# First stage of an eight-core audio-tower kernel: the projection bias as a 128-row product, low parts by accumulating loads out of SBUF, no first-row table, and other orders of loads and matmuls

## The chip, the cores and the metric

The kernel runs on all 8 cores of one Trainium2 chip, the same program on each, with four of the 32 sequences per core and no traffic between the cores. The time is the device time of the slowest core in microseconds (us). A core has five engines with a queue each: TensorE (PE, matmuls; PEld is its weight load), VectorE (DVE), ScalarE (ACT), GpSimd (POOL) and SyncE (SP, which here only issues DMAs). They are tied together by semaphores alone: the program is written by hand, engine by engine, and each engine runs its list in the order in which it is written.

## The reference

For each sequence `x` (375 x 128), with the sizes of this kernel:

```python
tau = sigmoid((x[:, -1] @ W.T + b) / 10 - 3)            # one decay per channel
h = conv(x, normalised powers of tau, 128 taps)          # -> 248 x 128
z = layernorm(h)                                          # over the 128 channels
u = silu(z @ Wu.T + bu); v = silu(z @ Wv.T + bv)          # 128 -> 384 each
a = rpe_net(lags)                                         # 3 layers of 128, then 384
o = irfft(rfft(v) * rfft(a))                              # long convolution over time
h = h + (u * o) @ Wo.T + bo
h = h + moe(layernorm(h))                                 # 8 experts, top 2, 128 -> 512 -> 128
```

The projections are computed in a split form: an operand is rounded to a high part (type fp32r) and the rest is its low part, and three products (high by high, low by high, high by low) stand for one fp32 product.

## The kernel before, in words

Four sequences make two groups of two (`t` = 0, 1; `TOK` = 496 tokens each, in four chunks of 124). The first stage, roughly the first 31 us of the trace, runs two threads of work through all engines at once.

The first thread is the position net: `net_mean`, `net_layer`, `net_bias` on PE, `net_rms_row` and `net_in` on ACT, `net_scale_row` on DVE; then `net_last`, `net_last_bias`, `net_last_scale`, a normalisation on DVE (`t_ss`, `t_rms`, `t_scale`, `t_g`), `fold` (two sums into `t_fold`), `lag_spectrum` (PE, needs the table `lag_table`), and `spectrum` (four products of the split g with the split output weights `wr_hi`, `wr_lo`).

The second thread is the tokens: DVE scans the convolution (`conv_start`, `conv_rest`, `conv_out` write `ht`), PE centres it (`centred`), ACT squares (`norm_in`) and keeps it (`norm_keep`), PE takes the variance (`variance`), ACT the root (`norm_rms`), DVE refines the reciprocal (`norm_rstd`) and lays it on a diagonal (`norm_spread`, line 1144), PE spreads it over the partitions (`spread_rstd`), DVE multiplies (`norm_xn`), ACT and DVE split the result (`norm_hi`, `norm_lo`, giving `hl1`). Then `v_chunk` (three matmuls of 384 columns each, lines 579 to 581) and `u_chunk` (`split_product`, lines 453 to 455) project it with `uv_hi`, `uv_lo`.

The bias of both projections rides in the weights. The centred tokens have a channel sum of zero, so channel 0 can be given away: `uv` comes from the host with its row 0 replaced by the bias, `uv_first` holds the former row 0 repeated under every other row, POOL subtracts one from the other (line 351), and channel 0 of the normed tokens is set to 1 by a scale and a bias column in `norm_keep` and by a `spread_mat` with one zero column and an extra row. ACT then rounds `uv_sb` to `uv_hi`, and POOL subtracts for the low part (line 363), as it does for `wr_lo` (line 361).

What follows is the same before and after the change: `forward(0)` (12 matmuls), the second group's `v_chunk`s, six `u_chunk`s, and from there `forward(b)`, products on DVE, `y_high` on ACT, `low_y` and `low_eo` on POOL, `inverse` on PE; at about 69 us the experts start, which fill PE to the end.

PE's order in the first stage is written out by hand, with `keep_busy(n)` (n idle matmuls of 128 columns) where it would stand still:

```python
            centred(1)
            keep_busy(3)
            net_last_scale()
            keep_busy(6)
            spread_rstd(0)
            keep_busy(3, 4, ident)
            variance(1)
            lag_spectrum(0)
            lag_spectrum(1)
            for k in range(GROUPS):
                v_chunk(k)
            spread_rstd(1)
```

Of the kernel before, what the change touches and what calls it, by code (L numbers as in the profile page):

```python
# [14 lines left out]
P = 128  # L15
# [28 lines left out]
C_END = C_BG + NE  # L44
R_BL, R_BR, R_END = 0, 3 * P, 3 * P + CH
# [3 lines left out]
def build(nc, x, start, lagw, uv, uv_first, wo, rows, w1, w2, lag_dft, fwd_parts, inv_parts, out):  # L49
    comb_dram = nc.dram_tensor("comb_dram", [T, NE * GROUPS, HALF], F32).ap()  # L50

    with ExitStack() as ctx:
# [18 lines left out]
        spread = [sb(f"spread{t}", [HALF + 1, GROUPS, HALF]) for t in range(T)]  # L71
# [31 lines left out]
        uv_first_sb = fb("uv_first_sb", [P, UV])  # L103
# [9 lines left out]
        rs1_v, rs1_y, rs1_t = (fb(n, [HALF, GROUPS]) for n in ("rs1_v", "rs1_y", "rs1_t"))  # L113
# [8 lines left out]
        wr_hi, wr_lo = (fb(n, [P, LAGS], F32R)[:, 0:CH] for n in ("wr_hi", "wr_lo"))  # L122
# [25 lines left out]
        def second_weights(half):  # L148
# [20 lines left out]
        hl1 = [mb(f"hl1{t}", [P, 2, TOK], F32R) for t in range(T)]  # L169
        mid.close()  # L170
# [24 lines left out]
        uv_in, uv_first_in = sem("uv_in"), sem("uv_first_in")  # L195
# [7 lines left out]
        uv_less, uv_hi_done, uv_lo_done, gate_done = (  # L203
            sem(n) for n in ("uv_less", "uv_hi_done", "uv_lo_done", "gate_done"))
# [111 lines left out]
        def _(pool):  # L316
# [5 lines left out]
            pool.memset(keep_col[:], 1.0).then_inc(consts, 1)  # L322
            pool.memset(first_col[:], 0.0).then_inc(consts, 1)
            pool.memset(spread_mat[:], 1.0).then_inc(consts, 1)
            pool.memset(ones[:], 1.0).then_inc(consts, 1)
            for t in range(T):
                pool.memset(spread[t][:], 1.0).then_inc(consts, 1)
            pool.wait_ge(consts, 7 + T)
# [23 lines left out]
            pool.wait_ge(start_in, 16)  # L352
            pool.tensor_copy(gate_hl[:, 0], start_sb[:, C_WG:C_WG + NE]).then_inc(gate_done, 1)
# [96 lines left out]
        def _(pe):  # L450
# [100 lines left out]
            def spectrum(m):  # L551
# [982 lines left out]
```

## Time and profile before

| | us |
|---|---|
| median of 3 runs (173.28 to 173.57) | 173.5 |
| the profiled execution, device time | 172.72 |
| its span, first to last instruction, slowest core | 171.0 |
| spans of the eight cores | 170.5 to 171.0 |
| PE, DVE, ACT, POOL busy in the span | 160.9, 134.7, 124.9, 75.5 |

The profile is of one execution, on core 7. Of its device time 1.72 us lie outside the span. Granted TensorE clock is 0.994 to 0.999 on all cores. PE is busy for 94% of the span, but that share holds idle matmuls too, and it is an average over stages with different limits.

### The profile page before, as it was taken

What the parts mean: (1) busy time and instruction counts of PE and PEld (TensorE: products, weight loads), DVE (VectorE), ACT (ScalarE), POOL (GpSimd) and SP (SyncE); (2) the same over time, 40 slices, a digit from 0 to 9 for tenths busy, and PEclk for the clock granted to TensorE, in tenths of its full rate; (3) what the DMA queues carried; (4) which work ended last, traced back from release to release, by engine and by line L of the source; (5) the groups of instructions that cost most, each with busy time, mean ns of one, the idle gap of its engine ahead of it and who ended that gap; (6) DMA issues with size and microseconds to landing.
All of it is one profiled execution on the core that took longest, in us unless ns stands there. A gap on an engine that the chain in (4) does not pass through costs nothing.

```text
span 171.0 us, 2581 instructions; the slowest of 8 cores (170.5 to 171.0 us)
## 1 busy us (share of the span) xinstructions
PE 160.9 (94%) x818; PEld 131.3 (77%) x818; DVE 134.7 (79%) x267; ACT 124.9 (73%) x226; POOL 75.5 (44%) x74
## 2 busy tenths in 40 slices
PE   7799999999987999999999999899999999999981
PEld 7346888989975688988876878678888878888870
DVE  7999989899999998474693855969887686676783
ACT  3556359999987456686883878677888888888840
POOL 7406700466578665600187084443034222443193
PEclk9999999999999999999999999999999999999998
DMA  5899940099216789543840000000005740000001
GB/s 64 288 273 243 229 126 30 6 244 296 58 14 108 123 169 285 84 83 58 253 171 0 0 0 2 0 0 0 4 4 83 257 197 4 2 0 0 0 0 59
DMA packets 4703, 16.31 MB, mean 95 GB/s; under 512 B 605, under 2 KB 1117, under 8 KB 4434
## 3 DMA queue, kind: packets, MB, share of 16 engines
q1 hardware_dynamic: 3538, 11.54, 24.0%
q0 software_dynamic: 1152, 4.62, 14.6%
q8 instruction: 6, 0.10, 0.2%
q14 instruction: 7, 0.06, 0.1%
HBM read 15.62 MB, written 0.54 MB: 94 GB/s over the span
## 4 chain that ended last, share of the span: by engine, by line
PE 70%; DVE 14%; issue 5%; DMA 4%; POOL 3%; ACT 2%; SPq 0%; DVEq 0%; POOLq 0%; ACTq 0%
PE ps L759 8%; PE ps L763 8%; PE ps L760 7%; PE ps L808 7%; PE ps L781 7%; PE ps L782 7%; DMA xt<-x_t 4%; PE ps L453 2%; PE ps L626 2%; PE ps L455 2%; PE ps L454 2%; PE ps L627 2%; PE ps L628 2%; PE ps L460 2%; DVE ys L1262 2%
## 5 line engine op out<-in xcount | busy, mean ns | idle before, releaser
L1438 DVE TENSOR_TENSOR hid_lo<-hid,hid_hi 128x496 fp32r<-128x496 f32 x63 | 47.7, 760 | 24.0 <-ACT hid_hi L1038 23.6
L1032 ACT ACTIVATE hid<-ps,start_sb 128x496 f32<-128x496 f32 x64 | 43.3, 676 | 18.4 <-PE ps L763 15.9
L435 POOL TENSOR_TENSOR h<-h,scaled 128x496 f32<-128x496 f32 x15 | 25.5, 1699 | 58.3 <-DVE scaled L1396 58.3
L1038 ACT ACTIVATE hid_hi<-hid 128x496 fp32r<-128x496 f32 x63 | 38.4, 610 | 0.0
L759 PE MATMUL ps<-hl,w_hi 128*128 128x496 f32 x64 | 26.3, 411 | 0.0
L781 PE MATMUL ps<-hid_hi,w_hi 128*128 128x496 f32 (+1 forms) x68 | 25.5, 375 | 0.0
L782 PE MATMUL ps<-hid_hi,w_lo 128*128 128x496 f32 (+1 forms) x68 | 25.4, 374 | 0.0
L763 PE MATMUL ps<-hl,w_hi 128*128 128x496 f32 x64 | 24.8, 388 | 0.0
L760 PE MATMUL ps<-hl,w_lo 128*128 128x496 f32 x64 | 24.7, 387 | 0.0
L808 PE MATMUL ps<-hid_lo,w_hi 128*128 128x496 f32 x60 | 23.4, 390 | 0.6 <-DVE hid_lo L1438 0.6
L626 PE MATMUL ps<-inv_hl,y_hi 124*128 124x248 f32 x48 | 14.5, 302 | 1.8 <-POOL y_lo L398 1.8
L781 PEld LDWEIGHTS ps<-hid_hi,w_hi 128*128 128x128 f32 x68 | 12.8, 188 | 2.3
L782 PEld LDWEIGHTS ps<-hid_hi,w_lo 128*128 128x128 f32 x68 | 12.8, 188 | 2.3
L759 PEld LDWEIGHTS ps<-hl,w_hi 128*128 128x128 f32 x64 | 12.0, 188 | 2.8 <-ACT hid L1032 0.5
L760 PEld LDWEIGHTS ps<-hl,w_lo 128*128 128x128 f32 x64 | 12.1, 188 | 2.6 <-issue 0.7
L808 PEld LDWEIGHTS ps<-hid_lo,w_hi 128*128 128x128 f32 x60 | 11.3, 188 | 3.5 <-DVE hid_lo L1438 1.4
L763 PEld LDWEIGHTS ps<-hl,w_hi 128*128 128x128 f32 x64 | 12.0, 188 | 2.4
L627 PE MATMUL ps<-inv_hl,y_hi 124*128 124x248 f32 x48 | 13.3, 278 | 0.0
L628 PE MATMUL ps<-inv_hl,y_lo 124*128 124x248 f32 x48 | 13.3, 277 | 0.0
L1396 DVE SCALAR_TENSOR_TENSOR scaled<-ps,start_sb,cb 128x496 f32<-128x496 f32 x15 | 10.9, 728 | 0.8 <-DMA cb<-comb_dram 0.8
L626 PEld LDWEIGHTS ps<-inv_hl,y_hi 124*128 124x128 f32 x48 | 9.0, 188 | 3.0 <-POOL y_lo L398 2.3
L398 POOL TENSOR_TENSOR y_lo<-yc,y_hi 124x768 fp32r<-124x768 f32 x4 | 7.7, 1924 | 7.7 <-ACT y_hi L965 7.7
(209 smaller groups left out, 331.5 us busy)
## 6 DMA issues: line engine op xcount, KB each, us to landing
cb<-comb_dram SPq DMA_DIRECT2D x8, 496.0 KB, 8.2
w_lo<-w POOLq DMA_DIRECT2D x6, 512.0 KB, 6.2
w_raw<-w SPq DMA_DIRECT2D x4, 512.0 KB, 19.3
w_raw<-w SPq DMA_DIRECT2D x2, 1024.0 KB, 9.6
inv_hl<-inv_parts POOLq DMA_DIRECT2D x1, 961.0 KB, 8.0
xt<-x_t SPq DMA_DIRECT2D x2, 375.0 KB, 6.5
out_t<-h SPq DMA_DIRECT2D x2, 248.0 KB, 5.4
lag_table<-lag_dft SPq DMA_DIRECT2D x1, 480.5 KB
```

What stands on the lines that cost most here:

```text
L435: pool.tensor_tensor(h2[t][:], h2[t][:], scaled[e % 2][:], ALU.add).then_inc(added, 1)
L626: pe.matmul(o, yh, hi, start=m == 0, stop=False, skip_group_check=True)
L627: pe.matmul(o, yh, lo, start=False, stop=False, skip_group_check=True)
L759: pe.matmul(o, w1_hi[:, e, w], hl3[t][:, 0], start=True, stop=False)
L760: pe.matmul(o, w1_lo[:, e, w], hl3[t][:, 0], start=False, stop=False)
L763: pe.matmul(o, w1_hi[:, e, w], hl3[t][:, 1], start=False, stop=True).then_inc(up_mm, 1)
L781: pe.matmul(o, w_hi, a, start=f == 0, stop=False)
L782: pe.matmul(o, w_lo, a, start=False, stop=False)
L808: pe.matmul(DOWN[e % 2][:, 0:TOK], w_hi, hid_lo[k % NR][:], start=False, stop=f == FC - 1).then_inc(down_mm, 1)
L1032: act.activation(hid[j % NH][:], bank[k % 2][:, 0:TOK], ACT.Relu, bias=col(C_B1 + k)).then_inc(hid_r, 1)
L1038: act.activation(hid_hi[j % NR][:], hid[j % NH][:], ACT.Copy).then_inc(hid_h, 1)
L1438: dve.tensor_tensor(hid_lo[k % NR][:], hid[j % NH][:], hid_hi[k % NR][:].bitcast(F32), ALU.subtract).then_inc(hid_l, 1)
```

## The change

- The bias leaves the weights. For v, each `v_chunk` gets a fourth matmul: `two_ones` (128 x 124, ones in rows 0 and 32) times `vb_pad` (128 x 384, the rounded bias in row 0, the rest of it in row 32, zeros elsewhere). For u, `u_silu` adds it as a bias column `bu_sb`, loaded 4 bytes at a time. `uv_first` is no longer loaded as a table; one row of it becomes row 0 of `uv_sb`. `keep_col`, `first_col`, `spread_mat` and the constants of `spread` go.
- The low parts `uv_lo` and `wr_lo` are no longer subtracted by POOL: ACT writes the negated rounded value, and a DMA issued by POOL adds `uv_sb` (`lagw_sb`) onto it, from SBUF to SBUF. `wr_hi` is copied by ACT now. The low part of the v bias is made in the same way.
- `norm_rstd` has four steps instead of five (the factor -0.5 moves into `half_neg`, the matrix that spreads), the `t_scale` copy goes, and half of the first group's `conv_out` moves from DVE to ACT.
- SP loads in another order: 64 KB of `lagw` first, the rows, then `xt0`, the v bias, the rest of `lagw`, `uv`, `xt1`, `lag_table`, and then the expert weights. `fwd_hl` (POOL's queue) waits for `xt1`.
- PE's order from `net_last_bias` to `spectrum` is new, with 6 idle matmuls instead of 12; the banks are dealt out anew; DVE and ACT follow.

On PE, after `net_last_bias`, this stands before (L520 `centred(1)`, L460 idle, L513 `net_last_scale`, L536 `spread_rstd(0)`, L526 `variance(1)`, L547 `lag_spectrum`, L579 to L581 a `v_chunk`):

```order
L520 MATMUL ps<-ht,centre 128x496
L460 MATMUL ps<-busy 128x128 x3
L513 MATMUL ps<-ones,n_scale 124x1 x4
L460 MATMUL ps<-busy 128x128 x6
L536 MATMUL ps<-spread,spread_mat 128x496
L460 MATMUL ps<-ident 128x128 x3
L526 MATMUL ps<-mean_col,sc 124x1 x4
L547 MATMUL ps<-lag_table,t_fold 128x248 x4
L579 MATMUL ps<-uv_hi,hl 124x384
L580 MATMUL ps<-uv_lo,hl 124x384
L581 MATMUL ps<-uv_hi,hl 124x384
```

And this after (L521 `net_last_scale`, L544 `spread_rstd(0)`, L528 `centred(1)`, L469 idle, L534 `variance(1)`, L582 to L585 a `v_chunk` with its bias product, of which a second follows, L555 `lag_spectrum`):

```order
L521 MATMUL ps<-ones,n_scale 124x1 x4
L544 MATMUL ps<-spread,half_neg 128x496
L528 MATMUL ps<-ht,centre 128x496
L469 MATMUL ps<-busy 128x128 x4
L534 MATMUL ps<-mean_col,sc 124x1 x4
L469 MATMUL ps<-busy 128x128 x2
L582 MATMUL ps<-vb_pad,two_ones 124x384
L583 MATMUL ps<-uv_hi,hl 124x384
L584 MATMUL ps<-uv_lo,hl 124x384
L585 MATMUL ps<-uv_hi,hl 124x384
```

The spreading of group 0 has moved ahead of the centring of group 1, and two v chunks ahead of the lag spectrum.

On POOL, this is the row of work in the first stage before, from the load of the forward table on:

```order
L345 DMA fwd_hl<-fwd_parts 124x992
L351 TENSOR_TENSOR uv_sb<-uv_sb,uv_first_sb 128x768
L353 CAST gate_hl<-start_sb 128x8
L355 TENSOR_TENSOR gate_hl<-start_sb,gate_hl 128x8
L359 CAST wr_hi<-lagw_sb 128x384
L361 TENSOR_TENSOR wr_lo<-lagw_sb,wr_hi 128x384
L363 TENSOR_TENSOR uv_lo<-uv_sb,uv_hi 128x768
L404 TENSOR_TENSOR spec<-spec,row_sb 1x384
```

And after:

```order
L359 CAST gate_hl<-start_sb 128x8
L361 TENSOR_TENSOR gate_hl<-start_sb,gate_hl 128x8
L365 DMA vb_pad<-vb_sb 1x16x24
L368 DMA fwd_hl<-fwd_parts 124x992
L370 DMA uv_lo<-uv_sb 128x768
L372 DMA wr_lo<-lagw_sb 128x384
L413 TENSOR_TENSOR spec<-spec,row_sb 1x384
```

The three large subtractions and a copy have gone from POOL; three DMAs stand in their place, behind `fwd_hl` in the same queue.

The diff, cut to what the prediction speaks of:

```diff
 @@ sync
             sp.dma_start(start_sb[:], start).then_inc(start_in, 16)
-            sp.dma_start(lagw_sb[:], lagw).then_inc(lagw_in, 16)
-            sp.dma_start(xt[0][:], x[:, 0:NB, :]).then_inc(x_in[0], 16)
+            sp.dma_start(lagw_sb[:, 0:P], lagw[:, 0:P]).then_inc(lagw0_in, 16)
             sp.wait_ge(zeroed, 3)
             sp.dma_start(row_sb[0:1], rows).then_inc(rows_in, 16)
+            sp.dma_start(xt[0][:], x[:, 0:NB, :]).then_inc(x_in[0], 16)
+            for row in (0, LOW_ROW):
+                sp.dma_start(vb_sb[row:row + 1], uv[0:1, CH:2 * CH]).then_inc(vb_in, 16)
+            sp.dma_start(lagw_sb[:, P:M_END], lagw[:, P:M_END]).then_inc(lagw_in, 16)
+            sp.dma_start(uv_sb[16:P], uv[16:P]).then_inc(uv_in, 16)
+            sp.dma_start(uv_sb[1:16], uv[1:16]).then_inc(uv_in, 16)
+            sp.dma_start(uv_sb[0:1], uv_first[1:2]).then_inc(uv_in, 16)
             for t in range(1, T):
                 sp.dma_start(xt[t][:], x[:, NB * t:NB * t + NB, :]).then_inc(x_in[t], 16)
-            sp.dma_start(uv_sb[:], uv).then_inc(uv_in, 16)
-            sp.dma_start(uv_first_sb[:], uv_first).then_inc(uv_first_in, 16)
+            sp.dma_start(lag_table[:], lag_dft).then_inc(lag_dft_in, 16)
 @@ gpsimd
-            pool.dma_start(fwd_hl[:], fwd_parts).then_inc(fwd_hl_in, 16)
-            pool.wait_ge(uv_in, 16)
-            pool.wait_ge(uv_first_in, 16)
-            pool.tensor_tensor(uv_sb[:], uv_sb[:], uv_first_sb[:], ALU.subtract).then_inc(uv_less, 1)
 ...
-            pool.tensor_tensor(wr_lo, lagw_sb[:, M_R:M_R + CH], wr_hi.bitcast(F32), ALU.subtract).then_inc(wr_done, 1)
-            pool.wait_ge(uv_hi_done, 1)
-            pool.tensor_tensor(uv_lo[:], uv_sb[:], uv_hi[:].bitcast(F32), ALU.subtract).then_inc(uv_lo_done, 1)
+            pool.wait_ge(x_in[1], 16)
+            pool.dma_start(fwd_hl[:], fwd_parts).then_inc(fwd_hl_in, 16)
+            pool.wait_ge(uv_neg_done, 1)
+            pool.dma_start(uv_lo[:], uv_sb[:], accum_op=ALU.add).then_inc(uv_lo_done, 16)
+            pool.wait_ge(wr_neg_done, 1)
+            pool.dma_start(wr_lo, lagw_sb[:, M_R:M_R + CH], accum_op=ALU.add).then_inc(wr_lo_done, 16)
 @@ tensor, v_chunk
                 if k == 0:
-                    pe.wait_ge(uv_lo_done, 1)
+                    pe.wait_ge(padded, 4)
+                    pe.wait_ge(vb_done, 16)
+                    pe.wait_ge(uv_lo_done, 16)
 ...
-                pe.matmul(o, th, uv_hi[:, CH:2 * CH], start=True, stop=False)
+                pe.matmul(o, two_ones[:], vb_pad[:], start=True, stop=False)
+                pe.matmul(o, th, uv_hi[:, CH:2 * CH], start=False, stop=False)
 @@ scalar
             for h in range(2):
                 net_in(1, h)
+            conv_out(0, 0)
             for h in range(2):
                 net_rms_row(1, h)
+            act.wait_ge(uv_in, 48)
+            act.activation(uv_hi[:], uv_sb[:], ACT.Copy)
             net_in(2, 0)
             norm_in(0)
             net_in(2, 1)
             for h in range(2):
                 net_rms_row(2, h)
+            act.activation(uv_lo[:], uv_sb[:], ACT.Copy, scale=-1.0).then_inc(uv_neg_done, 1)
             norm_rms(0)
 @@ vector, norm_rstd
-                rs1(dve.tensor_scalar(rs1_v[:], bank[6 + t][0:HALF, 0:GROUPS], LN_EPS, None, ALU.add))
 ...
-                rs1(dve.scalar_tensor_tensor(rs1_t[:], rs1_t[:], -0.5, rs1_v[:], ALU.mult, ALU.mult))
-                rs1(dve.scalar_tensor_tensor(rs1_y[:], rs1_t[:], 1.5, rs1_y[:], ALU.add, ALU.mult))
+                rs1(dve.scalar_tensor_tensor(rs1_t[:], variance_of(t), LN_EPS, rs1_t[:], ALU.add, ALU.mult))
+                rs1(dve.scalar_tensor_tensor(rs1_y[:], rs1_t[:], -3.0, rs1_y[:], ALU.add, ALU.mult))
```

## Rows read from the trace of the kernel before

**Rows 1.** Busy time by stretch: time, length, engines, clock, DMA share, GB/s.

```profile
15.00:20.00 5.00, 4.74 (x35) 3.80 (x33) 4.83 (x12) 2.25 (x4) 4.05 (x6) 1.00 1.04 243
20.00:25.00 5.00, 5.00 (x37) 4.42 (x36) 4.70 (x9) 1.86 (x5) 1.16 (x1) 1.00 0.62 153
50.00:55.00 5.00, 3.72 (x31) 3.43 (x30) 4.69 (x8) 4.57 (x8) 4.31 (x3) 1.00 0.67 105
```

**Rows 2.** Timeline of DVE and POOL, 14 to 22 us: start, length, engine, operation.

```profile
14.19 2.10 POOL L351 TENSOR_TENSOR uv_sb<-uv_sb,uv_first_sb 128x768 f32<-128x768 f32 x1 [8.05 <-DMA uv_first_sb<-uv_first]
14.60 1.95 DVE L1110 SCALAR_TENSOR_TENSOR n_scale<-n_scale,n_rms 1x248 f32<-1x248 f32 x1
...
18.39 1.01 POOL L361 TENSOR_TENSOR wr_lo<-lagw_sb,wr_hi 128x384 fp32r<-128x384 f32 x1
18.56 0.86 DVE L1162 SCALAR_TENSOR_TENSOR rs_y<-rs_t,rs_y 124x4 f32<-124x4 f32 x1
...
19.36 1.81 POOL L363 TENSOR_TENSOR uv_lo<-uv_sb,uv_hi 128x768 fp32r<-128x768 f32 x1
...
19.45 2.24 DVE L1144 TENSOR_TENSOR spread<-ident,rs_y 124x496 f32<-124x496 f32 x1
```

**Rows 3.** Timeline of the same operations elsewhere, and a DMA issued by POOL.

```profile
11.60 0.40 DVE L1110 SCALAR_TENSOR_TENSOR n_scale<-n_scale,n_rms 1x248 f32<-1x248 f32 x1
...
26.77 0.16 DVE L1162 SCALAR_TENSOR_TENSOR rs_y<-rs_t,rs_y 124x4 f32<-124x4 f32 x1
...
26.97 0.68 DVE L1144 TENSOR_TENSOR spread<-ident,rs_y 124x496 f32<-124x496 f32 x1
...
36.09 0.96 DVE L1262 TENSOR_TENSOR yc<-pr 124x768 f32<-124x768 f32 x1
36.15 0.93 POOL L369 DMA_DIRECT2D w_lo<-w  x1
```

**Rows 4.** Timeline of PE and ACT from net_last_bias to the first u chunk.

```profile
16.60 1.14 PE L503 MATMUL ps<-row_sb,n_scale 128*124 128x128 f32 x8 [0.26 <-DVE n_scale L1110]
...
18.27 0.84 ACT L901 ACTIVATE uv_hi<-uv_sb 128x768 fp32r<-128x768 f32 x1
...
18.66 0.83 PE L460 MATMUL ps<-busy 128*128 128x128 f32 x6
...
19.42 1.02 PE L513 MATMUL ps<-ones,n_scale 1*124 1x1 f32 x8
...
24.27 1.99 PE L547 MATMUL ps<-lag_table,t_fold 124*128 124x248 f32 x8
...
26.21 0.41 PE L579 MATMUL ps<-uv_hi,hl 128*124 128x384 f32 x1
...
28.39 1.00 PE L536 MATMUL ps<-spread,spread_mat 125*128 125x496 f32 x2
...
31.34 0.34 PE L453 MATMUL ps<-eo_hi,fwd_hl 124*124 124x384 f32 x1
...
35.74 0.19 PEld L453 LDWEIGHTS ps<-hl,uv_hi 128*128 128x128 f32 x1 [0.35 <-ACT V L925]
```

**Rows 5.** Timeline behind the last u chunk, engine by engine.

```profile
40.67 0.87 ACT L965 ACTIVATE y_hi<-ys 124x768 fp32r<-124x768 f32 x1
...
41.62 1.86 POOL L398 TENSOR_TENSOR y_lo<-ys,y_hi 124x768 fp32r<-124x768 f32 x1 [0.30 <-ACT y_hi L965]
43.43 1.85 POOL L390 TENSOR_TENSOR eo_lo<-eo,eo_hi 124x768 fp32r<-124x768 f32 x1
...
44.47 1.63 DVE L1262 TENSOR_TENSOR yc<-pr 124x768 f32<-124x768 f32 x1
```

**Rows 6.** Loads in the page: KB each, median us from issue to landing.

```profile
w_lo<-w POOLq DMA_DIRECT2D x6, 512.0 KB, 6.2
...
fwd_hl<-fwd_parts POOLq DMA_DIRECT2D x1, 480.5 KB, 11.6
```

**Rows 7.** Issues of w_lo at line 369: least, median and longest time to landing.

```profile
DMA to landing us min/median/max: 6.1/7.1/8.9
```

More of the change, by code:

```diff
@@ L70, in build @@
         ones = sb("ones", [HALF, P])
-        spread = [sb(f"spread{t}", [HALF + 1, GROUPS, HALF]) for t in range(T)]
+        spread = [sb(f"spread{t}", [HALF, GROUPS, HALF]) for t in range(T)]
         iota_e = sb("iota_e", [P, GROUPS, NE])
@@ L121, in build @@
         g_lo = fb("g_lo", [P, LAGS], F32R)
-        wr_hi, wr_lo = (fb(n, [P, LAGS], F32R)[:, 0:CH] for n in ("wr_hi", "wr_lo"))
+        fb("net_rest", [P, 2 * LAGS])
         n_scale = [fb(f"n_scale{l}", [P, LAGS]) for l in range(2)]
@@ L169, in build @@
         hl1 = [mb(f"hl1{t}", [P, 2, TOK], F32R) for t in range(T)]
+        wr_hi, wr_lo = (mb(n, [P, CH], F32R)[:] for n in ("wr_hi", "wr_lo"))
+        two_ones = mb("two_ones", [P, HALF], F32R)
+        vb_pad = mb("vb_pad", [P, CH], F32R)
+        bu_sb = mb("bu_sb", [P, MC])
         mid.close()
@@ L321, in _ @@
             pool.memset(ident[:], 0.0).then_inc(consts, 1)
[L322 to L324 removed]
             pool.memset(ones[:], 1.0).then_inc(consts, 1)
[L326 to L328 removed]
+            pool.memset(half_neg[:], -0.5).then_inc(consts, 1)
+            pool.wait_ge(consts, 5)
             pool.affine_select(out=centre[:], in_=centre[:], compare_op=ALU.not_equal, fill=1.0 - 1.0 / D,
@@ L697, in _ @@
                 net_last_bias(h)
+            net_last_scale()
+            spread_rstd(0)
             centred(1)
-            keep_busy(3)
-            net_last_scale()
-            keep_busy(6)
-            spread_rstd(0)
-            keep_busy(3, 4, ident)
+            keep_busy(4)
             variance(1)
+            keep_busy(2)
+            v_chunk(0)
+            v_chunk(1)
             lag_spectrum(0)
             lag_spectrum(1)
-            for k in range(GROUPS):
-                v_chunk(k)
+            v_chunk(2)
+            v_chunk(3)
             spread_rstd(1)
@@ L875, in norm_rms @@
                 act.wait_ge(eps_done, 1)
-                act.activation(rs1_r[t][:], bank[6 + t][0:HALF, 0:GROUPS], ACT.Sqrt, bias=eps_col[0:HALF]
-                               ).then_inc(rms1_done, 1)
+                act.activation(rs1_r[t][:], variance_of(t), ACT.Sqrt, bias=eps_col[0:HALF]).then_inc(rms1_done, 1)
             def norm_hi(t):
@@ L899, in _ @@
                            ).then_inc(t_sq_done, 1)
-            act.wait_ge(uv_less, 1)
-            act.activation(uv_hi[:], uv_sb[:], ACT.Copy).then_inc(uv_hi_done, 1)
+            act.activation(wr_lo, lagw_sb[:, M_R:M_R + CH], ACT.Copy, scale=-1.0).then_inc(wr_neg_done, 1)
             act.wait_ge(t_steps, 1)
             act.activation(t_rms[:], t_ss[:], ACT.Sqrt, scale=1.0 / P).then_inc(t_rms_done, 1)
+            norm_hi(0)
             norm_in(1)
+            norm_rms(1)
+            act.preload_act_table_set("silu_and_others")
             norm_keep(1)
-            norm_rms(1)
-            norm_hi(0)
-            act.preload_act_table_set("silu_and_others")
             def eo0_high(k):
@@ L924, in v_silu @@
                 act.wait_ge(v_mm, k + 1)
-                act.activation(V[b % 2][:, half], bank[4 + k % 4][0:HALF, 0:CH], ACT.Silu).then_inc(v_act, 1)
+                act.activation(V[b % 2][:, half], bank[V_BANKS[k]][0:HALF, 0:CH], ACT.Silu).then_inc(v_act, 1)
             def g_out(k):
@@ L958, in u_silu @@
                 act.wait_ge(u_mm, k + 1)
-                act.activation(u[k // MC][:, k % MC], bank[4 + k % 4][:, 0:TOK], ACT.Silu).then_inc(u_act, 1)
+                if k == 0:
+                    act.wait_ge(bu_in, 16)
+                c = k % MC
+                act.activation(u[k // MC][:, c], bank[UV_BANKS[k % 4]][:, 0:TOK], ACT.Silu, bias=bu_sb[:, c:c + 1]
+                               ).then_inc(u_act, 1)
             def y_high(b, k):
@@ L1182, in _ @@
                 conv_rest(0, b)
+            conv_out(0, 1)
             for h in range(2):
-                conv_out(0, h)
                 net_scale_row(1, h)
@@ L1364, in _ @@
                                   ).then_inc(eo0_lo_done, 1)
+            norm_xn(1)
             norm_lo(1)
```

142 lines of the change are left out of this document (76 added, 66 removed).

## The prediction

> **What bounds the kernel now.** I read first the busy times by stretch, then the timelines of PE and DVE through the first stage, then what stands behind the last u chunk, and the loads last. In the first stage PE looks full (5.00 of 5.00 from 20 to 25 us) and DVE nearly so, at a full granted clock [rows 1]. But part of PE's row is idle matmuls, and part of DVE's is waiting inside an instruction. An `n_scale` step of 248 columns took 1.95 us beside POOL's 2.10 us subtraction, the last `rs_y` step 0.86 beside the `wr_lo` subtraction, and the `spread` product 2.24 beside the `uv_lo` one [rows 2]; elsewhere the same three take 0.40, 0.16 and 0.68 [rows 3]. Each was held until POOL's instruction had ended: 19.45 + 2.24 = 21.69 is 0.52 behind the end of POOL's (19.36 + 1.81 = 21.17), and 0.5 is about the useful work of the product. So DVE lost 1.55 + 0.70 + 1.56 = 3.8 us to POOL on the way to group 0's spreading, and PE bridged it with idle matmuls.
>
> From 24.27 on PE is dense: lag spectrum, four v chunks (12 products from 26.21 to 28.39, 0.18 each), spreading and `spectrum`, `forward(0)` at 31.34, a wait of 0.35 before the first u product at 35.74 [rows 4]. Behind the last u chunk comes a chain of single links: the last `u` on ACT, `y_hi` at 40.67, `y_lo` on POOL at 41.62, `eo_lo` at 43.43 to 45.28, and the `yc` of sequence 1, ready on DVE at 44.47 and held to 46.10 by that `eo_lo` [rows 5]. What comes later (PE idles 1.3 us of the stretch from 50 to 55 [rows 1]) hangs on this chain, and behind it PE is the bound to the end. So the measure of the change is **when PE ends the u chunks**, one for one. What DVE gains before that counts only as far as it lets PE start `v_chunk(0)` sooner.
>
> **DVE and POOL.** The three subtractions leave POOL, so 3.8 us of holding go, and with them 0.14 for a dropped step of `norm_rstd`, 0.14 for the `t_scale` copy and some 0.45 for the half of `conv_out` that ACT takes. A DMA issued by POOL takes 0.93 and did not hold DVE: a `yc` with two inputs in SBUF, started 0.06 ahead of such an issue, took its usual 0.96 [rows 3]. So the new DMAs cost DVE nothing; if they held it, their three issues would give back at most 3 x 0.9 = 2.7 of the 3.8, all of it inside the cover that PE's own queue now gives (below). The spreading product of group 0 then ends near 17.3 instead of 21.7. That 4.4 us is not the gain, for PE is not ready for it.
>
> The Trainium skill (SBUF — State Buffer, Who interferes with whom) has VectorE and GpSimd share a port pair under an exclusive lock, which a VectorE instruction with two SBUF inputs contends for only with a GpSimd instruction that reads SBUF. By that rule all 3.8 us come back; the held rows here agree. The same page warns (the "DVE blocks DMA" trap) that descriptors of a GpSimd DMA are written by GpSimd, which one-input VectorE operations in a two-port mode lock out. By that rule the `uv_lo` DMA, issued near 15.5 beside `conv_out` of group 1, starts up to one such operation later; no row here shows it.
>
> **PE to the first v chunk.** `net_last_bias` waited 0.26 for a held `n_scale` [rows 4]; without it it starts at 16.35. From there PE's new list runs without a hole: bias products 1.1 (0.26 aside, by its 1.14), `net_last_scale` 1.0, spreading 0.85, centring 0.85 (same width), four idle 1.1 (three were 0.83), variance 0.8, two idle 0.55. The 0.85 is the step from 28.39 to 31.34 less 12 products of 0.18; the variance's eight tiny products go by those of `net_last_scale`. Sum 6.25: **v_chunk(0) could start at 22.6**. The others are then ready: DVE's `norm_xn(0)` near 19.3, the low half of group 0 near 22.05; ACT's two copies of 768 columns cost 0.84 each [rows 4] and lie in its waits, except that one stands ahead of `norm_rms(0)`, which then comes at about 15.5, still ahead of DVE's `conv_out`.
>
> **From v_chunk(0) to the u chunks.** Before: lag start 24.27 to `forward(0)` 31.34, 7.07. Now it is 8 products 1.45, lag 1.95, 8 products 1.45, spreading 0.85, spectrum 2.1: 7.8, because four bias products are added at 0.18. 22.6 + 7.8 = 30.4, which is 0.94 sooner. Then `forward(0)` 2.1 and the second four v chunks, 16 products instead of 12, 2.9: the first u product at 35.4 against 35.74. The added 0.72 takes the place of the 0.35 that PE waited for ACT. Net **0.34 sooner**. u's bias on ACT costs nothing per instruction, and its column has 10 us of slack.
>
> **The loads.** `xt0` now goes out about 1.2 us later but behind 64 KB instead of 384 KB of `lagw`; DVE asks for it at 7.7, so at most 0.1 is gained. `xt1` goes behind `uv`; DVE asks near 11.5, 1.0 or so behind where I put it. The load that matters is `uv_lo`: an accumulating DMA of 384 KB, issued near 15.5, when ACT has written the negated copy, and wanted at 22.6. It has 7.1 us. Nothing of before is the same. From below: the accumulating `w_lo` with nothing else in flight, 512 KB in 6.1 [rows 7], by size 4.6, landing at 20.1. From above: `fwd_hl`, 480.5 KB among the expert weights, 11.6 [rows 6], by size 9.3, landing at 24.8; and since `fwd_hl` itself, held back to `xt1`, stands ahead of it in the same queue, 26. The nearest row is the longest `w_lo`, 8.9 [rows 7]: accumulating, behind another POOL load, beside a load from SP. By size that is 6.7, so it lands at 22.2. I take it: hidden, with 0.4 to spare. SP's loads, at 243 GB/s from 15 to 20, fade to 153 from 20 to 25 [rows 1], and 384 KB of `uv_first` have gone from them, which speaks for it. Behind PE's wait for `uv_lo` stands everything, the lag spectrum too, so a late landing costs its full length. `wr_lo` is half the size, wanted near 28.3: hidden.
>
> The Trainium skill (DMA: Bandwidth & Descriptors, SWDGE vs HWDGE vs iDMA) says that an accumulating DMA can only be issued by GpSimd and that an engine takes turns between its two kinds of queue. By that rule `uv_lo` gets half of each engine while the expert weights last, which leans to the late landing; no row here gives a share for it.
>
> **Sum.** The profiled execution is 171.0 of span and 1.72 around it, 172.72; less 0.34 it is 172.38. It lies 0.8 under the median of 173.5, so on the median's scale **173.1**.
>
> **Rivals.**
> 1. *uv_lo lands late* (slower). PE stands at `v_chunk(0)` from 22.6 to the landing; it decides from a landing at 23.3 on (0.34 gained plus 0.35 of resolution). Landings of 23.3 to 26 give 173.5 + (0.4 to 3.1), most likely 24.0: 174.6. For it: the 11.6 of `fwd_hl` and its place in the queue. Against: the `w_lo` rows, and a source in SBUF.
> 2. *The yc of sequence 1 slips in ahead of eo_lo* (faster by more). Now DVE is late there because POOL held it earlier; in the new order the `y_lo` of sequence 0 comes behind the `eo` of sequence 2, DVE is free 0.5 sooner and waits for `forward(1)`. `yc` would be ready at 44.0 - 0.3 and `eo_lo` starts at 43.4 - 0.3; 0.5 decides. If it turns, `yc` ends about 1.15 sooner: 172.0. Any further time that PE finds before 22.6 goes the same way.
> 3. *Nothing arrives*: some 0.3 of my PE list is missing (a semaphore gap at each of seven steps at 0.05), and the added v products eat the rest: 173.5.
>
> **How the numbers follow.** The forecast 0.42, spread 172.5 to 173.8; late landing 0.28; the turned pair 0.20; nothing 0.10. A measurement of this kernel tells about 0.2% (0.35 us). The forecast lies at that edge, so it gives 0.24 faster, 0.16 same, 0.02 slower; late landing 0.26 slower, 0.02 same; turned pair 0.20 faster; nothing 0.02, 0.06, 0.02. Together 0.46 faster, 0.24 same, 0.30 slower. The range 171.9 to 174.9 holds the forecast, the turned pair and the landings up to 24.4, and leaves out the later landings and rarer gains, some 2 in 10.
>
> **What would show it.** The `spread` product of group 0 at 0.68 near 16.6 (POOL's holding gone). PE's first v product at 22.6 and what released it: if that is the DMA of `uv_lo`, rival 1. `forward(0)` near 30.4, the first u product near 35.4. The `yc` near 44: 0.95 long (rival 2) or 1.6 as now. Wrong would be: DVE as late as before, a wait for `xt1`, or time that goes after 60 us.

## The result, and the profile after

The changed kernel is slower: 181.29 us (median of 5, 180.25 to 182.3) against 173.5, a ratio of 1.0434 with a 95% interval of 1.0371 to 1.0496. The profiled execution took 180.25, its span 178.5 on core 1; before, 172.72 and 171.0. Medians are over all executions; the ratios leave out those in which the cores of a die were slowed.

Timeline of PE, then DVE, then POOL on core 1 after (columns as in [rows 2]; in brackets the idle time ahead and what ended it; an f32 product counts as two, so `x4` is the `keep_busy(2)` ahead of the v chunk):

```profile
10.56 0.66 PE L491 MATMUL ps<-n_relu,lagw_sb 128*128 128x248 f32 x2 [1.97 <-DMA lagw_sb<-lagw]
...
22.73 0.69 PE L469 MATMUL ps<-busy 128*128 128x128 f32 x4
27.93 0.65 PE L582 MATMUL ps<-vb_pad,two_ones 128*124 128x384 f32 x1 [4.51 <-issue]
28.38 0.52 PE L583 MATMUL ps<-uv_hi,hl 128*124 128x384 f32 x1
28.70 0.52 PE L584 MATMUL ps<-uv_lo,hl 128*124 128x384 f32 x1
...
37.80 0.34 PE L462 MATMUL ps<-eo_hi,fwd_hl 124*124 124x384 f32 x1
```

```profile
13.24 0.48 DVE L1144 SCALAR_TENSOR_TENSOR ee<-xt,coef 128x247 f32<-128x247 f32 x1 [0.67 <-DMA xt<-x_t]
...
15.92 0.70 DVE L1135 SCALAR_TENSOR_TENSOR n_scale<-n_scale,n_rms 1x248 f32<-1x248 f32 x2
...
17.91 0.16 DVE L1186 SCALAR_TENSOR_TENSOR rs_y<-rs_t,rs_y 124x4 f32<-124x4 f32 x1
18.11 0.67 DVE L1169 TENSOR_TENSOR spread<-ident,rs_y 124x496 f32<-124x496 f32 x1
```

```profile
13.53 0.57 POOL L368 DMA_DIRECT2D fwd_hl<-fwd_parts  x1 [4.86 <-DMA xt<-x_t]
16.55 0.95 POOL L370 DMA_DIRECT2D uv_lo<-uv_sb  x1 [2.45 <-ACT uv_lo L914]
19.26 0.86 POOL L372 DMA_DIRECT2D wr_lo<-lagw_sb  x1 [1.77 <-ACT wr_lo L922]
```

The holding of DVE in [rows 2] has gone: 0.67 for the `spread` product instead of 2.24. But PE, ready at 23.42 (22.73 + 0.69), stands 4.51 us before its first v product. The page calls that "issue"; the wait there is on three semaphores: the zeroed tiles, the v bias and `uv_lo`. `vb_pad`, asked for at 7.73, landed after 8.7 us, near 16.4. `uv_lo` came last (KB each, us from issue to landing):

```profile
w_raw<-w SPq DMA_DIRECT2D x4, 512.0 KB, 20.9
xt<-x_t SPq DMA_DIRECT2D x2, 375.0 KB, 5.2
lag_table<-lag_dft SPq DMA_DIRECT2D x1, 480.5 KB
fwd_hl<-fwd_parts POOLq DMA_DIRECT2D x1, 480.5 KB, 11.4
uv_lo<-uv_sb POOLq DMA_DIRECT2D x1, 384.0 KB, 11.2
```

16.55 + 11.2 = 27.8, and PE starts at 27.93. Busy time by stretch, against [rows 1] (the last row is 50 to 55 us of before, 7.5 us later):

```profile
20.00:25.00 5.00, 3.26 (x22) 2.44 (x20) 4.12 (x11) 3.15 (x5) 0.12 (x1) 1.00 1.24 229
25.00:30.00 5.00, 2.06 (x7) 2.10 (x8) 0.00 (x0) 0.49 (x2) 0.00 (x0) 0.62 0.36 93
30.00:35.00 5.00, 5.00 (x20) 4.55 (x19) 2.46 (x7) 2.28 (x7) 0.00 (x0) 0.70 0.05 13
57.50:62.50 5.00, 3.75 (x29) 3.32 (x28) 4.70 (x7) 4.26 (x8) 4.45 (x3) 1.00 0.67 105
```

The granted clock, 1.00 (2.4 GHz) throughout the first stage before, is 0.62 and 0.70 here: for part of these stretches PE runs at 1.2 GHz, having stood idle for 4.5 us just ahead. Its v products lie 0.32 apart (28.38 to 28.70) instead of 0.18. From the first v product to `forward(0)` it takes 9.87 us (27.93 to 37.80); at the full clock the same list takes 7.48 (24.02 to 31.50 in `e4_hold_w1`). So `forward(0)` comes 6.5 us later than in [rows 4]. The first u product comes 7.0 later (42.69 against 35.74), the `yc` of sequence 1 ends 7.2 later (53.29 against 46.10), and the span is 7.5 longer. Behind that little more is lost: PE's 3.75 us in the last row stand beside 3.72 before.

Packets of the DMA queues, stretches 14:16, 18:20 and 22:24 (q0 is POOL's queue, q1 SP's; packets, MB, time of the packets as a share of the 16 engines; packets that overlap can bring it over 100%):

```profile
q1 hardware_dynamic: 130, 0.48, 102.4%
q0 software_dynamic: 14, 0.00, 1.0%
...
q1 hardware_dynamic: 127, 0.40, 90.6%
q0 software_dynamic: 23, 0.09, 21.2%
...
q0 software_dynamic: 123, 0.33, 83.3%
q1 hardware_dynamic: 180, 0.11, 27.9%
```

POOL asked for `fwd_hl` at 13.53, and its queue moved next to nothing until SP's, filled by 10 us with 2 MB of `w1`, began to run down: in 16:18 SP's had 103.4% and POOL's not one packet. The 14 packets of q0 in 14:16, 0.00 MB, fit the last of `vb_pad`. The Trainium skill (DMA: Bandwidth & Descriptors, Queues, rings and completion order) has each engine take turns between the queues with work, packet by packet; 1.0% beside 102.4% is far from equal turns, and the measurement decides. Whether the pieces of `fwd_hl` already stood in POOL's queue by then the trace does not show.

### The profile page after: what moved, and what is told of

It is laid out like the page before. It is cut to its first block, busy times and chain, and to the rows that moved or that the text cites. A ratio compares the mean times of both kernels' runs of the same rounds, so it can differ in the third digit from the quotient of the medians.

```text
span 178.5 us, 2577 instructions; the slowest of 8 cores (175.5 to 178.5 us)
## 1 busy us (share of the span) xinstructions
PE 163.1 (91%) x814; PEld 133.4 (75%) x814; DVE 128.7 (72%) x262; ACT 128.4 (72%) x233; POOL 71.5 (40%) x68
## 4 chain that ended last, share of the span: by engine, by line
PE 71%; DVE 11%; issue 7%; DMA 4%; POOL 3%; ACT 2%; SPq 1%; DVEq 0%; POOLq 0%; ACTq 0%
PE ps L764 7%; PE ps L768 7%; PE ps L765 7%; PE ps L813 7%; PE ps L786 7%; PE ps L787 7%; DMA lagw_sb<-lagw 4%; PE ps L630 2%; DVE yc L1283 2%; PE ps L464 2%; PE ps L463 2%; PE ps L462 2%; PE ps L632 2%; PE ps L631 2%; PE ps L555 2%
```

## The experiments

Each kernel was timed beside the kernel before; medians, and ratios with their 95% intervals. Unless said otherwise an edit is to the changed kernel.

**1. Is it the wait, the clock, or the low part itself?**

`e1_uvlo_first`: `fwd_hl` is asked for behind `uv_lo` and `wr_lo`.

> The changed kernel with one edit: fwd_hl is loaded after uv_lo and wr_lo in POOL's queue instead of ahead of them. In the profile of the changed kernel PE stood 4.51 us at its first v product and uv_lo landed 11.2 us after its issue. Theory A, the place behind fwd_hl makes uv_lo late: without those 480 KB ahead it lands some 3 us sooner (near 24.5 instead of 27.8), the wait shrinks to 1 to 2 us, the clock stays up or recovers sooner, and the time is 181.3 less 3 to 5: 176.5 to 178.5. Theory B, POOL's queue moves nothing while SP's expert weights are in flight (its share was 0 to 1.3% from 12 to 18 us), so its place hardly matters: uv_lo lands 1.5 us sooner at most, 179 to 181. Then fwd_hl lands last of the three, near 28.

`e2_uvlo_pool`: `uv_lo` subtracted by POOL again, now right behind ACT's `uv_hi` and ahead of `fwd_hl` (the diff shows the two lines without their move).

```diff
-            pool.dma_start(uv_lo[:], uv_sb[:], accum_op=ALU.add).then_inc(uv_lo_done, 16)
+            pool.tensor_tensor(uv_lo[:], uv_sb[:], uv_hi[:].bitcast(F32), ALU.subtract).then_inc(uv_lo_done, 1)
```

> The changed kernel with one part undone: uv_lo is subtracted by POOL, as in the kernel before, right after ACT has written uv_hi (12.9 us), instead of by an accumulating load. Theory A, the load of uv_lo alone costs the change its time: no wait at the first v product, but POOL's 1.8 us holds DVE in group 1's convolution, and wr_lo (landed at 30.0 in the changed kernel, behind fwd_hl and uv_lo) comes next, needed near 29: 174.5 to 177. Theory B, the loss lies in the loads of lagw and xt1 and in the four more products: 180 or more.

`e3_busy`: 16 more idle products in the wait.

```diff
-            keep_busy(2)
+            keep_busy(18)
             v_chunk(0)
```

> The changed kernel with 16 more idle matmuls of 128 columns (some 4.4 us at full clock) ahead of the first v product, and nothing else. They lie in the wait for uv_lo. Theory A, part of the loss is the clock that fell in that wait: the 8 v products and the lag spectrum behind it took 5.3 us at the lower level against 3.4 at full clock, so 1.9 to 2.3 us come back: 179 to 179.5. Theory B, the low clock has another cause (the stretch after it is limited by something else): no difference, 181.3; if the idle matmuls outlast the landing on some cores it costs up to 0.5.

`e4_hold_w1`: SP holds `w1` back, and with it `wo` and `bu`, which stand behind it in SP's list.

```diff
+            sp.wait_ge(uv_lo_done, 16)
             for h in range(4):
                 sp.dma_start(w1_raw[:, 2 * h:2 * h + 2], ...
```

> The changed kernel with one wait added on SP: the four expert weight loads (2 MB) start only when uv_lo has landed. Theory A, the contention of SP's loads makes uv_lo late: fwd_hl lands near 19, uv_lo at 21 to 22.5, PE does not wait at its first v product (ready at 23.4), its clock stays up, and 4.5 + 2 us come back: 174.5 to 175.5. Theory B, the accumulating load out of SBUF is slow by itself (11 us whatever runs beside it): uv_lo still lands near 27, no gain, and the expert weights come later: 181 to 183.

Measured:

| | us | ratio | first v product | forward(0) |
|---|---|---|---|---|
| e1_uvlo_first | 178.7 | 1.0317 (1.03 to 1.0334) | 27.26 | 36.45 |
| e2_uvlo_pool | 175.14 | 1.006 (1.0026 to 1.0093) | 24.69 | 32.19 |
| e3_busy | 178.67 | 1.0273 (1.023 to 1.0317) | 28.60 | 36.09 |
| e4_hold_w1 | 173.86 | 1.0024 (0.9978 to 1.0069) | 24.02 | 31.50 |

`e4_hold_w1` alone takes back 7.4 of the 7.8 us, a little more than its theory A had: the cause is `uv_lo` behind SP's loads. Its queue in 14:16, its `uv_lo` and its first v product:

```profile
q0 software_dynamic: 76, 0.28, 71.1%
q1 hardware_dynamic: 38, 0.15, 26.5%
...
uv_lo<-uv_sb POOLq DMA_DIRECT2D x1, 384.0 KB, 7.8
...
24.02 0.41 PE L583 MATMUL ps<-vb_pad,two_ones 128*124 128x384 f32 x1 [1.18 <-issue]
```

The place behind `fwd_hl` matters less: ahead of it (`e1_uvlo_first`) `uv_lo` still takes 11.0 us. PE's wait is 4.35 us, and the median falls by 2.6, between the two theories. Of the 1.6 us between the profiled executions (178.63 and 180.25) 1.35 stand at `forward(0)`, half of it by an earlier start and half by less time at the low clock. In `e3_busy` `uv_lo` landed later (PE from 28.60), yet the time is 2.6 us less than the changed kernel's. PE from there on, and the stretch 26:28 of both, after first:

```profile
26.00:28.00 2.00, 0.07 (x1) 0.10 (x1) 0.00 (x0) 0.00 (x0) 0.00 (x0) 0.54 0.32 83
```

```profile
26.00:28.00 2.00, 0.86 (x8) 0.67 (x7) 0.00 (x0) 0.00 (x0) 0.00 (x0) 1.00 0.44 97
```

With a pause of 1.73 us instead of 4.51 the clock stays at 1.00, and 7.49 us lead to `forward(0)`. So against the forecast PE's v chunks start 5.3 us late (27.93 for 22.6), and the clock adds some 2.4 on the way to `forward(0)`. `e2_uvlo_pool` brings the holding back (an `ee` step of DVE took 2.07 beside POOL's 1.80 us subtraction instead of 0.48) and is still 6 us better than the DMA.

**2. What in the queue holds it?**

`e5_lag_first`: the two lag spectra ahead of the first v chunks, in the wait.

> The changed kernel with the two lag spectra (1.99 us of TensorE, at 30.6 in its trace) put ahead of the first two v products, so that they run in the wait for uv_lo; their table landed at 22.2, before TensorE came there at 23.4. Theory A (the late uv_lo is what the end pays for, and TensorE's clock falls with the length of the pause): the pause shrinks from 4.5 to about 2.5 us, 2.0 us come back at once, and the clock loses less than in the changed kernel (granted 0.62 and 0.70 in 25:35 there, 1.00 with the 1.7 us pause of the run with idle products): 177 to 179.5 us. Theory B (something behind the wait, the g_lo and spectra chain or fwd_hl, sets forward(0)): it stays at 180.5 to 182.

`e6_hold_first`: `e4_hold_w1` and `e1_uvlo_first` together.

> SyncE's four w1 loads wait for uv_lo as in e4_hold_w1, and the fwd_hl load is issued behind uv_lo and wr_lo as in e1_uvlo_first. Theory A (POOL's queue serves its transfers in order, and SyncE's queue is empty by then): uv_lo, issued near 16.5, lands at 20.5 to 22, TensorE goes into v_chunk(0) at 22.6 without a wait, forward(0) starts near 30.1, 1.4 sooner than in e4_hold_w1 (31.5), fwd_hl lands near 25: 172.3 to 173.2 us. Theory B (what holds the time behind 40 us is VectorE's yc beside POOL's eo_lo, 2.51 us in e4_hold_w1, wherever forward(0) starts): 173.6 to 174.1.

`e7_hold_half`: only the last two `w1` loads wait for `uv_lo`.

> Only the last two of SyncE's four w1 loads wait for uv_lo. Theory A (POOL's transfers move only once SyncE's queue has run empty; here that is near 16.5, against 18 to 20 in the changed kernel and 13.5 in e4_hold_w1): q0 starts near 16.5, uv_lo lands at 24.5 to 26, the pause is 1.5 to 3 us: 174.5 to 176.5 us. Theory B (the two queues share, and the time follows the bytes of SyncE's queue): uv_lo at the middle of 23.8 and 27.8, half of the clock's loss with it: 177 to 178.5.

`e8_hold_nobias`: `e4_hold_w1` without the eight bias products.

> e4_hold_w1 with the eight bias products of v_chunk left out (v is without its bias). Theory A (they lie on TensorE's full list: four of 0.175 us ahead of forward(0), four ahead of the u products): forward(0) 0.7 sooner than in e4_hold_w1 (30.8), first u product 1.4 sooner (35.0), POOL's eo_lo(1) clears yc(1) again (1.6 instead of 2.5 us): 172.2 to 173.1 us. Theory B (TensorE has slack there): as e4_hold_w1, 173.7 to 174.1.

Measured: `e5_lag_first` 178.19 (1.0244, 1.0193 to 1.0294), as the wait theory has it. `e6_hold_first` 173.19 (1.0001, 0.9961 to 1.004): `uv_lo` lands in 4.0 us and PE does not wait. So its path is not slow by itself, and DVE's operations beside its issue, which the prediction weighed, did not hold it there. `e8_hold_nobias`, whose v lacks its bias, took 171.64 (0.9867, 0.9819 to 0.9914), less than either theory had. That is 2.2 us under `e4_hold_w1`, more than the 1.4 us that the prediction counted for the eight products (eight at 0.18). Where the rest lies is not shown; the `yc` of sequence 1 is 0.4 us shorter there (2.08 against 2.51).

`e7_hold_half` missed both theories: 179.85 (1.0371, 1.0316 to 1.0426). `uv_lo` took 11.1 us and PE waited 4.30. Its q0 did start early, at 14 us (76.8% in 14:16), but at 24:26 the queues were still at this:

```profile
q0 software_dynamic: 37, 0.06, 17.0%
q1 hardware_dynamic: 18, 0.06, 8.2%
```

Together that is a quarter of the 16 engines: a few had work left and the others none. `e6_hold_first` shows whose, in 12:14 and 14:16, where SP's queue holds `lag_table` alone:

```profile
q1 hardware_dynamic: 49, 0.19, 25.2%
...
q1 hardware_dynamic: 52, 0.20, 24.7%
```

Four of sixteen engines carry this table of 124 rows. The Trainium skill (DMA: Bandwidth & Descriptors, Why a DMA increments its semaphore by 16 and not by 1) gives the rule: a load goes to the largest number of engines up to 16 that divides the outer dimension of both its sides, which for 124 is 4. The row agrees.

`e9_spread`: the table in two loads.

```diff
-            sp.dma_start(lag_table[:], lag_dft).then_inc(lag_dft_in, 16)
+            sp.dma_start(lag_table[0:112], lag_dft[0:112]).then_inc(lag_dft_in, 16)
+            sp.dma_start(lag_table[112:HALF], lag_dft[112:HALF]).then_inc(lag_dft_in, 16)
```

> The changed kernel, with the lag_table load (124 rows, 480.5 KB) issued as 112 rows and 12 rows. In e6_hold_first SyncE's queue has only this load left from 12 to 16 us, and its share is 25.2% and 24.7%: four of sixteen engines carry it; it is issued at 6.2 and lands at 22.2 in the changed kernel. Theory A (these four engines, with lag_table in the way of the w1 loads and of uv_lo, land uv_lo last): lag_table lands near 12, uv_lo at 25 to 26.5 instead of 27.8, the pause of TensorE 2 to 3 instead of 4.5 us: 177.5 to 180 us. Theory B (the bytes of SyncE's queue hold uv_lo, however they lie on the engines): 180.8 to 182.

`e10_hold_spread`: the same on `e6_hold_first`.

> e6_hold_first (w1 loads behind uv_lo, fwd_hl behind wr_lo) with lag_table issued as 112 and 12 rows. Theory A (loads no longer set anything behind 20 us there, uv_lo landed at 20.2 and TensorE came at 22.9; only xt of group 1, whose last four landings were 13.0 to 13.6 against 11.9 for the others, comes sooner, and VectorE's 0.76 us wait for it goes): 0.3 to 0.8 sooner than e6_hold_first's 173.2: 172.4 to 172.9. Theory B: same as e6_hold_first, within 0.2.

`e12_before_spread`: the same on the kernel before.

> The kernel before with lag_table issued as 112 and 12 rows, nothing else. Theory A (no wait of the first stage there rests on lag_table, w1's last landings at 25 to 28, or wo): 173.2 to 173.7 us, within 0.2% of the kernel before. Theory B (the four engines delay something there too): 172.4 to 173.0.

Measured: 178.2 (1.0269, 1.0236 to 1.0302), `uv_lo` in 9.8 us and the wait down to 2.78; 173.5 (1.0008, 0.9973 to 1.0042), no gain over `e6_hold_first`; 173.93 (1.0017, 0.9994 to 1.004). The spreading is worth 3 us of the 7.8 in the changed kernel, where PE waits for `uv_lo`, and nothing in the kernel before. That the four engines are the ones that finish `uv_lo` last is the reading that fits; no row here names the engines.

**3. Where does the gain stay, with uv_lo in time?**

`e11_all`: `e10_hold_spread` with the rest of `lagw` and `xt1` ahead of `uv`, and three bias products in the place of idle ones.

> e10_hold_spread and two edits: the rest of lagw and xt of group 1 are asked for ahead of uv, and the bias products of the first three v chunks stand where four idle products stood, ahead of the wait for uv_lo. Theory A (the first stage is a chain from the lagw rest at 10.2, for which TensorE waits 1.58, through the scales, to v_chunk(0) at 22.9, and TensorE is full from there to 40): the rest of lagw lands near 9, xt near 11, v_chunk(0) starts 1.0 to 1.5 sooner, and three bias products of 0.175 leave the full list: forward(0) at 28.5 to 29.3 instead of 30.4, 171.0 to 172.2 us. Theory B (what lies behind 40 us, ScalarE's silu chain and the eo_lo beside yc, gives nothing back): 172.8 to 173.4.

It took 177.58 (1.0184, 1.0133 to 1.0236), more than either theory had. The order only moved the waits to other loads, the worst to the 1.5 KB of `bu`, last in SP's queue (ACT):

```profile
42.28 1.80 ACT L987 ACTIVATE u<-ps,bu_sb 128x496 f32<-128x496 f32 x3 [5.87 <-DMA bu_sb<-uv]
```

`e13_bias_early`: `e10_hold_spread` with the bias products moved and `bu` ahead of `lag_table`.

```diff
-            keep_busy(2)
+            for k in range(3):
+                pe.matmul(bank[V_BANKS[k]][0:HALF, 0:CH], two_ones[:], vb_pad[:], start=True, stop=False)
             v_chunk(0)
```

> e10_hold_spread with the bias products of the first three v chunks in the place of the four idle products ahead of v_chunk(0), and the bu load asked for ahead of lag_table (it was the last of SyncE's loads; in e11_all it landed so late that ScalarE stood 5.87 us for it). Theory A (TensorE is full from v_chunk(0) to 45 us, and the end follows it): 23.26 stays the start of v_chunk(0) or comes 0.1 later, three products of 0.175 us leave the list, forward(0) starts near 30.3 instead of 30.75, the first u product near 35.2 instead of 35.65: 172.9 to 173.2 us. Theory B (the end follows POOL's train of y_lo, y_lo, eo_lo and VectorE's yc(1) beside it, 2.53 us in e10_hold_spread against 1.63 in the kernel before, which moves with ScalarE's y_hi at 38.44): all of these move by the same 0.4, so the time is the same as by A, and the yc(1) is still 2.0 to 2.5 us long; the next run tells the two apart.

`e14_yhigh`: and `y_high(0, 0)` ahead of `u_silu(2)`.

> e13_bias_early with ScalarE's y_hi(0,0) one place earlier, ahead of the third u activation (0.6 us); yc(0) is ready at 36.2 in e10_hold_spread and y_hi starts at 38.44 behind three u activations. Theory A (TensorE's list alone sets the end): as e13_bias_early, within 0.15, or 0.1 to 0.3 worse if a u product waits for its bank. Theory B (POOL's train sets it): y_lo(0,0), y_lo(0,1)'s wait and eo_lo(2) start 0.3 to 0.6 sooner, yc(1) lies less beside eo_lo and takes 1.6 to 2.0 us: 172.3 to 172.8 us, 0.3 to 0.7 under e13_bias_early.

Measured 174.05 (1.0013, 0.9986 to 1.0041) and 173.61 (0.9992, 0.9959 to 1.0025): all the times forecast for the two were missed. The cores of `e13_bias_early` tell why (span and granted clock of each core):

```profile
core 0: 168.8 us, clock 0.998
core 1: 171.1 us, clock 0.999
core 2: 168.9 us, clock 0.995
...
core 7: 173.5 us, clock 0.986
```

In the profiled execution of before all eight lie between 170.5 and 171.0 and start `forward(0)` between 31.03 and 31.38. Here seven are at 168.8 to 171.1; core 7 starts it at 33.27. There ACT stood for the v bias, with the position net behind it:

```profile
10.05 0.52 ACT L903 ACTIVATE vb_pad<-vb_sb 1x384 fp32r<-1x384 f32 x1 [3.60 <-DMA vb_sb<-uv]
```

The first stage now hangs on loads that land at different times in different cores, and the metric takes the last. `e15_order` (`xt1` ahead of `uv`, ACT's copies of `uv` and `wr` behind the last network row) took load waits out of the front; `e16_order_yhigh` adds the edit of `e14_yhigh`.

> e13_bias_early with xt of group 1 asked for ahead of uv, and ScalarE's two copies of uv and two of wr's weights moved behind the last network row, so that none of them stands ahead of the first stage's chain. Theory A (the gain is there in most cores, and the slowest core loses it to its own late loads: in e14_yhigh core 4 waits for no load, starts forward(0) at 28.58 and spans 168.7, while core 5 waits 2.19 us for xt and spans 171.6; in the kernel before all cores start it at 31.03 to 31.38): the waits for xt shrink, forward(0) starts at 28.5 to 30 in all cores, the slowest core's span falls to 169.5 to 170.5: 172.0 to 172.9 us. Theory B (what is lost lies behind 40 us, in all cores): 173.4 to 174.

> e15_order with y_hi(0,0) one place earlier on ScalarE, as in e14_yhigh. Theory A (the slowest core's loads set the end; POOL's train behind 38 us is worth little): within 0.3 of e15_order. Theory B (POOL's train): 0.3 to 0.6 under it.

174.79 (1.0038, 0.9997 to 1.0079) and 175.44 (1.0074, 1.0039 to 1.011): missed again, though no core of `e15_order` starts `forward(0)` later than 30.59. The place of `y_high` gave 0.4 us in one pair and cost 0.65 in the other, with intervals that overlap, so it shows nothing. On core 3 of `e15_order` `forward(0)` starts at 29.97, and then PE meets this:

```profile
44.94 0.58 PE L631 MATMUL ps<-inv_hl,y_hi 124*128 124x248 f32 x1 [3.79 <-DMA inv_hl<-inv_parts]
```

`inv_hl`, on POOL's queue, was asked for at 30.21 and took 14.7 us (8.0 before). Until 34 us it stood behind the `w1` loads that the hold had pushed there, and then beside SP's `w2`, asked for at 30.92. The queues in 30:32 and 36:38:

```profile
q1 hardware_dynamic: 179, 0.65, 97.0%
...
q0 software_dynamic: 40, 0.29, 74.5%
q1 hardware_dynamic: 23, 0.15, 39.2%
```

Four cores of `e13_bias_early` and six of `e10_hold_spread` wait for it too, for 0.4 to 2.4 us; the kernel before and `e4_hold_w1` do not. Three cores of `e6_hold_first` had this wait already, none of them the slowest.

`e17_hold_w2`: `e13_bias_early` with `fwd_hl` first again, and SP's next large load behind `inv_hl`. `e18_w2_order`: the same with the order of `e15_order`.

```diff
+            sp.wait_ge(inv_in, 16)
             sp.dma_start(w2_raw[0][:], w2[:, 0:EH]).then_inc(w2_in[0], 16)
```

> e13_bias_early with fwd_hl asked for ahead of uv_lo again (SyncE's queue is nearly empty from 14 to 20 us now), and SyncE's 1024 KB load of w2 waiting until inv_hl has landed. Theory A (POOL's inv_hl, 961 KB, meets the w2 load and the delayed w1 loads as uv_lo met the w1 loads: TensorE waits for it before the first inverse product, 0.8 to 1.9 us in four cores of e13_bias_early, 3.79 in core 3 of e15_order, and not in the kernel before): inv_hl lands before 40 us, these waits go, the earlier forward(0) of most cores reaches the end: 172.0 to 173.0 us. Theory B (the wait for inv_hl only stands where POOL's y_lo would let TensorE wait anyway): 173.5 to 174.2.

> e17_hold_w2 with the order of e15_order: xt of group 1 ahead of uv, ScalarE's copies of uv and of wr's weights behind the last network row. Theory A: in e15_order and e16_order_yhigh the waits left were those for fwd_hl (0.3 to 1.7 us) and inv_hl (0.2 to 3.8), both gone here; forward(0) at 28.5 to 30 in all cores: 171.3 to 172.5 us. Theory B (loads in the first 12 us still differ between the cores, and the slowest core sets the time): 173.0 to 174.

Measured 173.01 (0.9966, 0.994 to 0.9992) and 172.36 (0.9947, 0.9917 to 0.9977). No core waits for `inv_hl`; the page of `e18_w2_order` has it in 7.1 us and `fwd_hl` in 4.7. What holding `w2` and moving `fwd_hl` are worth singly was not tried. The spans of `e18_w2_order`:

```profile
core 0: 168.8 us, clock 0.994
core 1: 170.4 us, clock 1.000
core 2: 169.1 us, clock 0.999
core 3: 172.3 us, clock 0.990
```

This version is 0.5% faster than the kernel before, by an interval that leaves out 1, and 9 us faster than the changed one; it is also the best of many tries. What is left shows in core 3, where PE waited 2.31 us for the rest of `lagw` at 10.91 and `forward(0)` starts at 32.14; the others are at 168.7 to 170.4. This execution took 174.13, more than the median.

## Why the prediction was wrong

- **DVE and POOL.** Right: the three held operations took 0.70 for two, 0.16 and 0.67. It ended at 18.8 instead of 17.3, because of the waits in the next point. By the lock of the Trainium skill (SBUF — State Buffer, Who interferes with whom), as the prediction tells it, the time comes back once POOL no longer reads SBUF beside DVE; these rows agree.
- **PE to the first v chunk**, "v_chunk(0) could start at 22.6": PE was ready at 23.42, 0.8 late. The list was nearly right (from `net_last_bias` at 16.89 it took 6.53, I had 6.25; the 0.28 is about what rival 3 held possible, and my 0.85 for a spreading is 0.79 with the 0.18 that I named for a product); its start was not. I let the rest of `lagw` pass without a landing time, and it held PE for 1.97 us at 10.56; `xt1` held DVE for 0.67.
- **The loads, the step that failed**: "it lands at 22.2. I take it: hidden, with 0.4 to spare". It landed at 27.8, beyond even my upper bound of 26. The half of each engine that I had allowed POOL's queue beside SP's was nothing in 16:18. I scaled a duration by size from rows in which the queue of SP was not full, 8.9 [rows 7], and took SP's fading from 20 us on for help; in the changed kernel SP had asked for everything by 11 us, and 2 MB of it stood ahead. The row to go by was `fwd_hl`, 11.6 [rows 6], among the same loads. Its landing was set less by its size than by the moment when SP's queue ran down, so scaling it to 9.3 was the error: `uv_lo` took 11.2, and `uv_lo` issued ahead of `fwd_hl` 11.0. With SP's loads held it took 7.8 behind `fwd_hl` and 4.0 ahead of it.
- **Rival 1**, at a chance of 0.28, was the mechanism, with its price short: it allowed 3.1 us. Missing were 1.8 us of later landing and the clock, 2.4 us, which no sentence of the prediction had. The three make 7.3 of the 7.8.
- **From v_chunk(0) to the u chunks**, 7.8: 7.48 to 7.49 at the full clock. Right, and so was the price of the second four (2.9; 2.79 in `e4_hold_w1`, 33.61 to 36.40). In the changed kernel it took 9.87, by the clock.
- **"One for one" behind the u chunks**: with 0.66 us of later u start `e4_hold_w1` ends its `yc` of sequence 1 0.9 later than [rows 5] (44.49 + 2.51 = 47.00), since `eo_lo` begins 0.15 ahead of it and holds it longer. Rival 2 went the other way. In the changed kernel, too, `eo_lo` starts first:

```profile
50.63 1.84 POOL L399 TENSOR_TENSOR eo_lo<-eo,eo_hi 124x768 fp32r<-124x768 f32 x1
50.78 2.51 DVE L1283 TENSOR_TENSOR yc<-pr 124x768 f32<-124x768 f32 x1
```

- **"hidden" for wr_lo**: it took 10.7 from 19.26, to 30.0; only the late v chunks covered it.

## What to carry to other kernels

Where a subtraction becomes a transfer, put it into the transfers' own timetable: what has been asked for before it, on every queue, and on how many of the engines; an issue that waits for nothing is not a transfer that waits for nothing. Give a transfer that an engine waits for a clear queue by holding back the bulk loads, then look what the held loads meet next. And read all the cores, for the slowest is the time. Where loads set the stage, the cores end further apart: from the shortest to the longest span it is 3.2 us in `e13_bias_early` and 4.0 in `e15_order`, in the median execution, against 1.4 to 1.5 in the kernel before beside them.

## What the runs showed that I had not expected

- POOL's queue had at most 1.3% of the engines from 12 to 18 us, beside 94.4 to 103.4% for SP's, which had been asked first. The kernel before has the reverse. POOL asked for `inv_hl` at 31.86 and SP for `w2` at 32.53; in 34:36 SP's queue moved nothing, and in 38:40 it had the most:

```profile
q0 software_dynamic: 66, 0.51, 102.5%
...
q1 hardware_dynamic: 55, 0.45, 77.2%
q0 software_dynamic: 22, 0.06, 21.8%
```

  That the order of asking decides fits both, but not the 74.5 and 39.2% of `e15_order` above, where SP asked 0.7 us after POOL and both moved. It was not tried by itself.
- 384 KB from SBUF to SBUF with accumulation took 4.0 us with the queue clear (`e6_hold_first`), 7.8 behind `fwd_hl` (`e4_hold_w1`) and 11.2 behind `w1` and `fwd_hl`.
- In the four kernels timed together as `e5_lag_first` to `e8_hold_nobias` the granted clock was 0.81 for some 12 us from between 33 and 43 us on, with PE full, whatever the kernel; this row is of `e6_hold_first`. The kernel before, timed beside them, had a mean clock of 0.982 instead of 0.997 and took no longer (173.55). No run varies what could cause it, and what it cost the four is not shown.

```profile
34.00:36.00 2.00, 2.00 (x12) 1.93 (x11) 1.86 (x3) 1.64 (x5) 1.90 (x2) 0.81 1.15 263
```
